# Products of the identity in the gaps of a graph layer's final chain

**Profile.** One profiled execution on the slowest core, in us unless ns is written; L12 is line 12 of the kernel. 1 busy time (PEld: TensorE's weight loads), 2 busy tenths in 40 slices (PEclk: granted clock), 3 DMA queues, 4 the chain that ended last, 5 costly groups with the idle time before them and its releaser, 6 DMA issues. The chain is left out here.

```text
span 1989.2 us, 44436 instructions
## 1 busy us (share of the span) xinstructions
PE 1874.9 (94%) x18541; PEld 1380.8 (69%) x18541; DVE 1200.6 (60%) x2699; ACT 853.4 (43%) x1971; POOL 307.2 (15%) x417
## 2 busy tenths in 40 slices
PE   3599979999999999999979999999999999999699
PEld 3254545555555555555558888888888888888487
DVE  6899987666666666666505555555555555555422
ACT  1577765666566666666602222222222222222200
POOL 3143110000000000000011111111111111111100
PEclk7799989999999999999989999999999999999789
DMA  3133322222322223222253433333433344432462
GB/s 98 55 115 104 100 83 98 119 109 98 130 98 122 107 98 130 98 122 106 98 188 133 138 136 136 129 129 133 135 132 136 138 139 138 139 138 98 133 200 72
DMA packets 78659, 239.28 MB, mean 120 GB/s; under 512 B 12603, under 2 KB 45307, under 8 KB 65899
## 3 DMA queue, kind: packets, MB, share of 16 engines
q1 hardware_dynamic: 62205, 212.42, 29.7%
q10 hardware_dynamic: 14076, 19.25, 2.7%
q0 software_dynamic: 2176, 4.75, 0.9%
HBM read 125.59 MB, written 111.62 MB: 119 GB/s over the span
## 5 line engine op out<-in xcount | busy, mean ns | idle before, releaser
L1314 PE MATMUL ps<-hs,at 128*128 128x512 f16 x2401 | 668.5, 378 | 0.4 <-POOL at L1131 0.4
L1532 PEld LDWEIGHTS ps<-at,big 128*128 128x128 f16 x9604 | 556.4, 98 | 45.2 <-issue 8.9
L1532 PE MATMUL ps<-at,big 128*128 128x128 f16 x9604 | 577.5, 219 | 7.4 <-DMA at<-at_scratch 7.4
L1370 ACT CAST at<-ps 128x392 f16<-128x392 f32 x784 | 376.3, 488 | 286.8 <-PE ps L1275 271.5
L1275 PE MATMUL ps<-big 128*128 128x98 f16 x3136 | 471.1, 208 | 7.9 <-DVE big L1215 7.9
L1275 PEld LDWEIGHTS ps<-big 128*128 128x128 f16 x3136 | 297.4, 98 | 141.9 <-DVE big L1215 9.5
L1314 PEld LDWEIGHTS ps<-hs,at 128*128 128x128 f16 x2401 | 229.9, 97 | 148.7 <-issue 1.3
L1215 DVE TENSOR_TENSOR big<-iota_lo,key_lo 128x1024 f16<-128x1024 f16 x392 | 269.3, 687 | 0.0
L1215 DVE TENSOR_TENSOR big<-iota_hi,key_hi 128x784 f16<-128x784 f16 x392 | 219.8, 561 | 0.0
L1643 DVE SCALAR_TENSOR_TENSOR big<-ps,small,blogb 128x512 f32<-128x512 f32 x49 | 36.8, 751 | 230.2 <-PE ps L1568 230.2
L1747 POOL TENSOR_TENSOR key_lo<-key_lo,big 128x512 f32<-128x512 f32 (+1 forms) x49 | 62.0, 1265 | 663.0 <-ACT big L1702 663.0
(11 more groups left out here) (282 smaller groups left out, 2310.7 us busy)
## 6 DMA issues: line engine op xcount, KB each, us to landing
at_scratch<-at SPq DMA_DIRECT2D x49, 1568.0 KB, 5.1
at<-at_scratch SPq DMA_DIRECT2D x49, 1568.0 KB, 6.8
xT_scratch<-big SPq DMA_DIRECT2D x98, 128.0 KB, 1.7
big<-xT_scratch SPq DMA_DIRECT2D x49, 256.0 KB, 3.2
wT_scratch<-big ACTq DMA_DIRECT2D x49, 256.0 KB, 2.0
big<-in_x_dram SPq DMA_DIRECT2D x96, 128.0 KB, 2.5
big<-wT_scratch SPq DMA_DIRECT2D x37, 256.0 KB, 3.7
out_dram<-hs ACTq DMA_DIRECT2D x48, 128.0 KB
```

Source lines behind the costliest of these rows:

```text
L1314: mm = te.matmul(ps[:, 2 + b, :], lhsT=at[:, b, k * P:(k + 1) * P], rhs=hs[:, k, :], start=(k == 0), stop=(k == T - 1))
L1370: a.copy(to.rearrange("p k (i j) -> p k i j", j=WIN), ps[:, BANKS[m % len(BANKS)], 0:UW * KC].rearrange("p (i k j) -> p k i j", i=UW, j=WI ...
L1532: mm = te.matmul(ps[:, b, c * NT:(c + 1) * NT], lhsT=hs2[:, k, h * C + c * P:h * C + (c + 1) * P], rhs=at[:, b, k * P:(k + 1) * P], start= ...
```

**Old kernel.**

| What | Value |
|---|---|
| median of three runs | 1991.46 us (1989.37 to 1993.24) |
| profiled execution | 1991.08 us, span 1989.2 us, mean granted clock 0.971 |
| PE busy in the whole span | 1874.9 us (94%) |
| final chain, first product to first output tile | 1868.28 to 1897.28 us |
| lines 1799, 1801, 1803 in the chain of waits | 2.08, 1.71 and 1.30 us |
| line 1816 in the chain of waits | 2.09 us |
| line 1830, all output tiles | 87.19 us, from 1897.28 |
| start of the first three sums of line 1909 | 1901.10, 1903.35 and 1905.08 us |
| granted clock, 1901 to 1902 us, 1902 to 1903 us | 0.50, 1.00 |

**Reference program.**

```python
xn = _layernorm(x)
x = x + gnn(xn, edges) + mix(xn)
# ffn, on layernorm(x):
slice_token = einsum('bhnc,bhng->bhgc', fx_mid, slice_weights)
slice_token = slice_token / (slice_norm[..., None] + 1e-05)
q, k, v = slice_token @ W_q, slice_token @ W_k, slice_token @ W_v
attn = softmax(einsum('bhgc,bhkc->bhgk', q, k) * SCALE)
out_slice = einsum('bhgk,bhkc->bhgc', attn, v)
out_x = einsum('bhgc,bhng->bhnc', out_slice, slice_weights)
return x + out_x @ W_out + b_out
```

**Patch.** Behind each step of PE in the final chain stands a run of products of the f16 identity (128x128) by itself, into the first 128 columns of PSUM bank 1 or 0. Each is written over by the next; nobody reads them, and no semaphore is raised by them. There are 40, 10, 18, 60, 10, 10 and 18, in this order. `P` is 128.

```diff
+                def fill(n, bank):
+                    for _ in range(n):
+                        te.matmul(ps[:, bank, 0:P], lhsT=ident16[:, :], rhs=ident16[:, :], start=True, stop=True)
+
                 ...
                 mm.then_inc(pe_step, 1)
+                fill(40, 1)
                 pe.wait_ge(dve_step, 1)
                 for p in range(HB):
                     mm = te.transpose(ps[:, 3, p * P:(p + 1) * P], tok[:, p, :], ident[:, :])
                 mm.then_inc(pe_step, 1)
+                fill(10, 1)
                 pe.wait_ge(act_step, 1)
                 ...
                     mm = te.matmul(ps[:, 6, p * P:(p + 1) * P], lhsT=tokT[:, p, :], rhs=bdv, start=True, stop=True)
                 mm.then_inc(pe_step, 1)
+                fill(18, 1)
                 pe.wait_ge(act_step, 2)
                 pe.wait_ge(dve_step, 2)
                 ...
                     mm = te.matmul(ps[:, 7, p * P:(p + 1) * P], lhsT=qT[:, p, :], rhs=kT[:, p, :], start=True, stop=True)
                 mm.then_inc(pe_step, 1)
+                fill(60, 1)
                 pe.wait_ge(dve_step, 4)
                 ...
                     mm = te.transpose(ps[:, 0, p * P:(p + 1) * P], at_w[:, p, :], ident[:, :])
                 mm.then_inc(pe_step, 1)
+                fill(10, 1)
                 pe.wait_ge(act_step, 4)
                 ...
                     mm = te.matmul(ps[:, 1, p * P:(p + 1) * P], lhsT=vv[:, p, :], rhs=atT[:, p, :], start=True, stop=True)
                 mm.then_inc(pe_step, 1)
+                fill(10, 0)
                 pe.wait_ge(act_step, 5)
                 ...
                     if p % 2 == 1:
                         mm.then_inc(pe_step, 1)
+                fill(18, 0)
                 pe.wait_ge(pmat_ready, 2)
```

**Predicted.** The final chain, where PE, DVE and ACT wait for one another, and the output tiles on PE were taken to set the end. Gain 8.35 us, cost some 0.9, net 7.4: 1984.0 us, range 1981.0 to 1988.0.

**Effect.** Change in run time: -0.38%.

The kernel with the 166 products takes 1984.81 us (median of seven runs, 1980.3 to 1985.64), beside 1992.38 us for the kernel before (seven runs). The ratio is 0.9962, with a 95% interval of 0.9951 to 0.9973: faster by 7.6 us. Single executions spread more than that: of 27 of the kernel before, measured beside the first four experiments (median 1991.46 us), two took 1985.1 and 1985.6 us, with a mean granted clock of 0.975 where most had about 0.970; where in the kernel they kept the clock is not known.

A forecast was written before the change was run, and what follows sets the result against it.

The forecast's parts named there:

- the clock, not the waits: Final chain: nothing is removed; fillers in the waits were expected to keep up PE's clock, which fell to 0.50.
- The gain on the chain: Final chain through the first two output tiles: steps run at full clock, 8.35 us saved in all.
- The terms of the transposes: Lines 1795 and 1812 of the final chain: at full clock each saves about 0.45 us.
- the values: Line 1816 of the final chain: at full clock it saves 0.9 us.
- q, k and v: Lines 1799, 1801 and 1803 of the final chain: at full clock they save 0.9, 0.75 and 0.4 us.
- The projection's work: Line 1820 of the final chain: full clock saves 1.9 of its 3.78 us.
- The first two output tiles: Behind the projection: 3.8 and 2.25 us where later tiles take 1.73; full clock saves 2.6 us together.
- The cost, put at 0.9 us: Final chain: the last fillers overrun their gap by 0.45 us, and reloading weights may add as much.
- The last 18 products: Fillers ahead of the first output tile: 1.1 us in a gap of 0.68, an overrun put at 0.45 us.
- the 62 of the 28 like products: Price of one filler at full clock, 62 ns, from line 1532, where 28 products took 1.73 us.
- The reloading of weights behind a filler: Over the whole final chain: may add as much as the 0.45 us overrun of the last 18 products.
- The way to the other side: Final chain: clock stays at half, fillers take 0.124 us each and overrun their gaps, 2001 us; slower given 0.06.

The follow-up runs named there:

- the first four experiments: Kernel after with only the 40 and 60 products (1982.62 us), only the short-gap ones (1987.86), all products two columns wide (1991.32), and those doubled in number (1991.93).

**Why the prediction was right.**

The main cause of the measured 7.6 us is TensorE's clock. Before, it fell from 2.4 to 1.2 GHz at the end of each of the two waits of 3.5 and 3.9 us in the final chain, and the steps behind them ran at half clock; with products in these waits it stays at 2.4 GHz, a granted clock of 1.00 in place of 0.50 from the transposes behind the softmax to the output tiles. With products in those two waits alone the kernel took 1982.62 us (0.9956 of before, 0.9940 to 0.9972). With products of two columns in place of 128, at all seven places and twice as many, PE was occupied nearly as long, the clock fell, and the kernel took 1991.93 us (0.9997, 0.9986 to 1.0008).

Page "TensorE: Matmul & The Clock Gate" of the Trainium skill says in "Part 1: The HAM clock gate" that "the default state is throttled, and activity releases the throttle". The traces agree in part: the clock was 0.50 behind an idle stretch of 3.9 us, and 1.00 again after about 3.1 us of unbroken work behind the first of the two waits and 5.2 us behind the second when only the short gaps were filled; but with two-column products it fell to 0.50 while PE was shown as busy.

Point by point:

- That the clock, not the waits, is what the added products (fillers) can move: right. From the start of the scores to the next transposes, the scores themselves and then the softmax on DVE and ACT, it is 5.02 us in both kernels, although 60 products now run in that time. Not all of the seven gaps had to be filled: without the 66 products in the five short ones (0.7 to 1.2 us) the chain took 28.87 us, with them 29.07.
- The gain on the chain, put at 8.35 us: somewhat too high. The terms of the transposes, 0.45 us each, and of the values, 0.9, were 0.46 and 0.91; q, k and v, put at 2.05, gave 2.13. The projection's work fell from 3.78 to 1.99 us, 1.79 instead of 1.9. The first two output tiles gave 2.36 instead of 2.6: the forecast let both take the 1.73 us of later ones, and the first took 1.98 to its sum. Together the terms measured 8.11 us.
- The cost, put at 0.9 us: the term that was mis-sized. The last 18 products overran their gap by 0.17 us, not 0.45: from the projection to the first output tile it is 2.84 us with them and 2.67 without. The 60 ran at 58.5 ns each (3.51 us), not the 62 of the 28 like products in an earlier stage that were taken as their price, and left 0.51 us of the wait idle. The reloading of weights behind a filler, feared to double the cost, shows nowhere: the eight instructions of the scores behind 18 fillers take 1.16 us as before. In the trace the weight load of the first of the 60 starts 0.11 us ahead of its product, under the end of the scores. The same page of the Trainium skill says in "Architectural detail" that PE's queue can pull weight loads ahead of running products; this row agrees.
- Not in the sum: the first products of the chain and the gap behind them took 0.21 us longer in the trace of after. The fillers come behind those products, and the traces of the experiments have 3.58 to 3.73 us for those products, also where no filler follows them. The clock was half at their start in both traces; in the kernel before it was back about 0.5 us ahead of their end, in the kernel after only for the last 0.3 us. So this is no cost of the fillers, but the point at which the clock returned in that execution.
- The way to the other side, the clock staying at half while fillers overrun every gap, to 2001 us: it did not come, though part of it is seen in the kernel with the products of the two long waits left out. There ten fillers took 1.27 us at half clock in gaps of 0.68, and the kernel was still faster than before (1987.86 us, 0.9978 of before), as the unbroken work brought the clock back.

That the total came so close is in part luck, as the errors cancel: the gain was put 0.24 us too high and the cost 0.73 us too high, and the 0.21 us were not foreseen. 8.11 less 0.17 and 0.21 is the 7.73 us of the chain; 7.4 us were forecast, and the medians differ by 7.6.

**What to carry to other kernels.**

Where short PE steps alternate with waits on other engines, read the granted clock step by step: the price of a wait is not only its length, but the half clock on the steps behind it, here 7.7 us on a chain of 36.8. Fill the long waits with independent full-width products that end ahead of the wait's end, raise no semaphore and write where nobody reads. Short gaps can be left empty as long as the clock is held (here 0.68 us, and the 1.29 us that the fillers left of the first long wait; idle stretches between that and 3.5 us were not tried by themselves); if a long wait cannot be filled, filling the short gaps behind it still brought the clock back sooner.

**What the runs showed of the hardware.**

- The same gap does different things at the two levels. Before, three gaps of 0.68 us followed the second loss, and the clock stayed at 0.50 from 1888.3 to 1902 us, nearly 14 us; with those gaps filled it was back 5.2 us after the transposes began. Behind the first loss, from the start of the transposes to the clock's return, it was 6.3 us with one empty gap and 3.1 with it filled. With the long waits filled, the same three empty gaps left the clock at 1.00 throughout.
- The fall, too, came at no fixed time: about 3.0 and 3.9 us after PE's last product in the two waits before, and about 3.2 and 2.2 us in the same waits with only the short gaps filled (one trace each).
- Products of two columns, each with its load of 128x128 weights, followed one another every 27 ns (3.29 us for 120) and showed PE as busy. The granted clock fell to 0.50 among them after about 1 us, although PE had been at work since the scores. Which part of a product holds the clock was not separated further.
